# A graph-network layer on one core: the row of scores is spread by two DMAs instead of four transposes

## The chip, the cores and the metric

The kernel runs on one NeuronCore of a Trainium2 chip. The metric is the time of one execution on the device, in microseconds. Three runs of the kernel before took 346.73 to 347.15 us, with a median of 346.89 us.

## The reference, cut to what matters

Sixteen graphs (G = 16) of 512 nodes with 256 features are worked on independently. For each one:

```python
Xw = X @ Wv + bv
sj = Xw @ aw[:d, 0]
si = Xw @ aw[d:, 0]
e = leaky_relu(sj[:, None, :] + si[:, :, None] + ab[0], negative_slope=0.2)
alpha_matrix = A * jnp.exp(e)
transition = alpha_matrix / (jnp.sum(alpha_matrix, axis=-1, keepdims=True) + 1e-12)
for k in range(3):
    H = H + Xk @ Wk[k] + bk[k]
    Xk = transition @ Xk
x = layernorm(x + relu(H), axis=-1)
```

The layer is evaluated from the inside out: with G_k = X Wk, H = G_0 + T (G_1 + T G_2), so the transition matrix T is applied twice, each time to 256 columns. The scores sj and si are two numbers per node and come out of the same product as G_0.

## The kernel before, in words

Every fp32 product is split into three products of reduced-precision parts (high·high, high·low, low·high), so a "product" below is three matmuls per block of 128 source rows. The arrays `xT_hi/xT_lo`, `g2_hi/g2_lo`, `al_hi/al_lo`, `v_hi/v_lo` are such pairs. A graph has four blocks b of 128 nodes, and four parts of the work on TensorE:

- `products_a` (L275): G_1 and G_2 of block b, 6 matmuls of 512 columns into one of two banks of `ps_a`. ScalarE takes them out (`leave_a`, L460, two instructions), VectorE forms the low part of G_2 (`g2_low`, L633), and only then may the bank be written for block b + 2.
- `products_b` (L289): G_0 and the two score columns, 6 matmuls of 258 columns into the one bank `ps_b`. VectorE takes it out into `g0s` (`leave_b`, L624).
- `apply_1` (L338): alpha times G_2, 12 matmuls for each target block into `ps_u[b]`. Two more columns of the right-hand side (L354 to L358, columns 256 and 257) give the row sums.
- `apply_2` (L363): alpha times v, where v = G_1 + (alpha G_2) / rowsum, 12 matmuls for each target block.

alpha is held transposed: partition = source node j, free axis = target node i. `exponential` (L480) needs si of all 512 targets along the free axis, the same in all partitions. `spread_si` (L309) makes that row with four transposes of the broadcast column `g0s[:, b, SI]` into the bank `ps_z`. The leaky relu is exp(max(e, 0.2 e)); the kernel takes exp(0.8 ...) and a row factor f = exp(0.2 sj) apart (`factor`, L470): alpha = max(exp(...), 1) * adj (`times_adj`, L644), and f is put on G_1, G_2 and the row sums: as ScalarE's scale in `leave_a`, as the two extra columns of `g2_hi/g2_lo` (L478, `f_low` L639) and as one more small VectorE step in the chain from row sums to v (`invert_f`, L672).

The order of every engine is written out by hand and synchronised by counting semaphores. All engines run a software pipeline with one step per graph. In the step of graph g, TensorE does (L423 to L438):

```
products_a(g+1: 1,2)  products_b(g+2: 0)  products_a(g+1: 3)  apply_2(g: 0,1,2)
products_b(g+2: 1)    apply_2(g: 3)       products_b(g+2: 2)  apply_1(g+1: 0)
products_b(g+2: 3)    apply_1(g+1: 1)     spread_si(g+2)      apply_1(g+1: 2)
products_a(g+2: 0)    apply_1(g+1: 3)
```

ScalarE's step (L561) is: `leave_a` 0, `v_high` 0, `leave_a` 1, `v_high` 1, `leave_a` 2 and 3, `alpha_high` 0 and 1 for graph g + 1; the layer norm of graph g - 1; then `factor`, `split_x` and the four `exponential` of graph g + 2, and the first deviations of graph g. VectorE's step (L763) has the matching `g2_low`, `v_low`, `times_adj`, `alpha_low`, `hidden`, `leave_b`, `residual` in an order of its own, with `times_adj` half 0 of graph g + 2 near its end. SyncE's queue issues three loads for each graph (L166 to L177): xT (512 KB), adj (1 MB) and x (512 KB), each after a wait for its buffer. ScalarE's queue issues the store of the result (L521).

Of the kernel before, what the change touches and what calls it, by code (L numbers as in the profile page):

```python
# [28 lines left out]
ALU = mybir.AluOpType  # L29
# [11 lines left out]
def build(nc, xT, adjT, x, WvT, a_bv, ab, Wk, bk, out):  # L41
# [22 lines left out]
    with ExitStack() as ctx:  # L64
# [16 lines left out]
        c_col = sb("c_col", [P, 1])  # L81
# [11 lines left out]
        factors = [sb(f"factors{u}", [P, NB, 2]) for u in range(PAR)]  # L93
        g2_hi = [sb(f"g2_hi{u}", [P, NB, U1], F32R) for u in range(PAR)]
        g2_lo = [sb(f"g2_lo{u}", [P, NB, U1], F32R) for u in range(PAR)]
# [5 lines left out]
        rcp_f = sb("rcp_f", [P, NB])  # L101
# [16 lines left out]
        ps_b = ps("ps_b", [P, 512])  # L118
        ps_z = ps("ps_z", [P, N])
# [11 lines left out]
        stored = [sem(f"stored{u}") for u in range(PAR)]  # L131

# [17 lines left out]
        fh_ready = sem("fh_ready")  # L150
        f_ready = sem("f_ready")
        rcpf_done = sem("rcpf_done")
# [29 lines left out]
        def _(sp):  # L182
# [26 lines left out]
            for u in range(PAR):  # L209
                load_xT(1, u)  # L210
                load_adj(1, u)
                load_x(0, u, first=True)
            with sp.Fori(2, G // PAR, 1) as q:
                for u in range(PAR):
                    load_xT(q, u)
                    load_adj(q, u)
                    load_x(q - 1, u)
            for u in range(PAR):
                load_x(G // PAR - 1, u)
# [16 lines left out]
        def _(pool):  # L236
# [6 lines left out]
            nc.gpsimd.memset(minus_half[:, :], -0.5).then_inc(zeroed, 1)  # L243
            pool.wait_ge(zeroed, 3)
# [48 lines left out]
        def _(pe):  # L293
# [14 lines left out]
            def products_b(g4, u, b, start=False):  # L308
# [19 lines left out]
            def spread_si(g4, u):  # L328

                pe.wait_ge(g0s_ready, done(g4, 4))  # L330
                if not isinstance(g4, int) or g4 > 0:
                    pe.wait_ge(exp_done, g4)
                for b in range(NB):
                    end = nc.tensor.transpose(ps_z[:, b * P:(b + 1) * P],  # L334
                                              g0s[u][:, b, SI:SI + 1].to_broadcast([P, P]), ident[:, :])
                end.then_inc(z_done, 4)

            def apply_1(g4, u, b, after_first=False, sources=range(NB)):  # L338

                if b == 0 and sources[0] == 0:  # L340
                    pe.wait_ge(f_ready, done(g4, 4))
# [8 lines left out]
                for j in sources:  # L350
# [5 lines left out]
                    nc.tensor.matmul(ps_u[:, b, 0:U1], al_hi[u][:, j, cols], g2_lo[u][:, j, :], start=False,  # L356
# [30 lines left out]
            for k in range(KB):  # L387
                for e in range(KB):
                    end = nc.tensor.matmul(ps_z[:, 2 * k:2 * k + 2], wvT[:, e, k * P:(k + 1) * P], a_bv_sb[:, e, 0:2],
                                           start=e == 0, stop=e == KB - 1)  # L390
# [7 lines left out]
            nc.tensor.matmul(ps_b[:, 0:D + 2], ones[0:STEPS, :], bk_ab[:, :], start=True, stop=False)  # L398
            for e in range(KB):
                end = nc.tensor.matmul(ps_b[:, D:D + 2], a_bv_sb[:, e, 2:3].to_broadcast([P, P]), a_bv_sb[:, e, 0:2],  # L400
                                       start=False, stop=e == KB - 1)
# [5 lines left out]
            spread_si(0, 0)  # L407
# [5 lines left out]
            products_b(4, 1, 3, start=True)  # L413
            for b in ALL:
                apply_1(0, 0, b, sources=ALL[:2])
            spread_si(4, 1)
# [3 lines left out]
            with pe.Fori(0, LOOPED, 8) as pair4:  # L420
                for u in range(PAR):
# [13 lines left out]
                    spread_si(g4 + 8, u)  # L435
# [9 lines left out]
            apply_2(LOOPED, 0, 3, bank=ps_b[:, 0:D])  # L445
# [7 lines left out]
        def _(act):  # L453
# [6 lines left out]
            def leave_a(g4, u, b):  # L460
# [5 lines left out]
                f = factors[u][:, b, 0:1]  # L466
                nc.scalar.activation(g2_hi[u][:, b, 0:D], ps_a[:, b % 2, D:WA], ACT.Copy, scale=f)  # L467
                nc.scalar.activation(g1[u][:, b, :], ps_a[:, b % 2, 0:D], ACT.Copy, scale=f).then_inc(g1_ready, 1)  # L468

            def factor(g4, u):  # L470

                act.wait_ge(g0s_ready, done(g4, 4))
                if not isinstance(g4, int) or g4 >= 8:
                    act.wait_ge(v_done, done(g4, -4))
                nc.scalar.activation(factors[u][:, :, :], g0s[u][:, :, D:WB], ACT.Exp, scale=0.25)\  # L475
                    .then_inc(factors_done, 4)
                act.wait_ge(factors_done, done(g4, 4))
                nc.scalar.activation(g2_hi[u][:, :, D:U1], factors[u][:, :, :], ACT.Copy).then_inc(fh_ready, 4)  # L478

            def exponential(g4, u, b):  # L480

                if b == 0:
                    act.wait_ge(z_done, done(g4, 4))
                    if not isinstance(g4, int) or g4 > 0:
                        act.wait_ge(al_ready, g4)
                nc.scalar.activation(alpha[:, b, :], ps_z[:, :], ACT.Exp, scale=-1.0, bias=g0s[u][:, b, SJ:SJ + 1])\  # L486
# [66 lines left out]
            for b in range(NB):  # L553
                exponential(4, 1, b)
# [6 lines left out]
            def step(q, g4, u, first=False, prepare=True, split=True, xT_loads=0, stores=0):  # L561
# [23 lines left out]
            step(0, 0, 0, first=True, xT_loads=32)  # L585
            step(0, 4, 1, xT_loads=48)

            with act.Fori(1, LAST - 1, 1) as q:
                step(q - 1, 8 * q, 0, xT_loads=16 * q + 32, stores=16 * q)
                step(q, 8 * q + 4, 1, xT_loads=16 * q + 48, stores=16 * q)  # L590
            step(LAST - 2, LOOPED - 8, 0, xT_loads=16 * LAST + 16, stores=16 * (LAST - 1))
            step(LAST - 1, LOOPED - 4, 1, split=False, stores=16 * (LAST - 1))
# [3 lines left out]
            v_high(LOOPED, 0, 0)  # L596
            leave_a(LOOPED + 4, 1, 1)
            v_high(LOOPED, 0, 1)
            leave_a(LOOPED + 4, 1, 2)
            alpha_high(LOOPED + 4, 1, 0)  # L600
# [16 lines left out]
        def _(dve):  # L617
# [6 lines left out]
            def leave_b(g4, u, b, start=False):  # L624
# [4 lines left out]
                bank = ps_u[:, b, 0:WB] if start else ps_b[:, 0:WB]  # L629
# [3 lines left out]
            def g2_low(g4, u, b):  # L633
                dve.wait_ge(g1_ready, done(g4, b + 1))
                nc.vector.scalar_tensor_tensor(g2_lo[u][:, b, 0:D], ps_a[:, b % 2, D:WA], factors[u][:, b, 0:1],  # L635
                                               g2_hi[u][:, b, 0:D].bitcast(F32), ALU.mult, ALU.subtract)\
                    .then_inc(g2_ready, 1)

            def f_low(g4, u):  # L639
                dve.wait_ge(fh_ready, done(g4, 4))  # L640
                nc.vector.tensor_tensor(g2_lo[u][:, :, D:U1], factors[u][:, :, :],
                                        g2_hi[u][:, :, D:U1].bitcast(F32), ALU.subtract).then_inc(f_ready, 4)

            def times_adj(g4, u, half, loads=0):  # L644

                dve.wait_ge(exp_done, done(g4, 2 * half + 2))
                if half == 0:
                    dve.wait_ge(adj_loaded[u], loads)
                two = alpha[:, 2 * half:2 * half + 2, :]
                nc.vector.scalar_tensor_tensor(two, two, 1.0, adj_in[u][:, 2 * half:2 * half + 2, :], ALU.max,  # L650
                                               ALU.mult)\
                    .then_inc(alpha_done, 2)
# [19 lines left out]
            def invert_f(g4, u, half):  # L672
                rows = slice(2 * half, 2 * half + 2)
                dve.wait_ge(rcp_done, done(g4, 2 * half + 2))
                nc.vector.tensor_tensor(rcp_f[:, rows], rcp[u][:, rows], factors[u][:, rows, 0], ALU.mult)\
                    .then_inc(rcpf_done, 2)

            def combine(g4, u, half):

                dve.wait_ge(rcpf_done, done(g4, 2 * half + 2))  # L680
                for b in range(2 * half, 2 * half + 2):
                    nc.vector.scalar_tensor_tensor(v[u][:, b, :], ps_u[:, b, 0:D], rcp_f[:, b:b + 1], g1[u][:, b, :],
# [212 lines left out]
```

## Time and profile before

| quantity | value |
|---|---|
| timed runs, median | 346.89 us |
| timed runs, lowest and highest | 346.73 and 347.15 us |
| profiled execution: span from first to last instruction | 347.9 us |
| TensorE busy | 338.1 us |
| VectorE busy | 258.7 us |
| ScalarE busy | 228.8 us |
| GpSimd busy | 48.7 us |
| granted TensorE clock, mean | 0.992 |

The page gives of the profiled execution its span, and no other time of its own. Busy times are unions over the instructions of an engine. Matmuls are pipelined: each lasts longer in the record than the distance to the next one, so TensorE's pace is read from starts. In the chain of waits, which is cut at the releases, the same matmuls stand about 0.17 us later than in the timeline.

### The profile page before, as it was taken

The numbers are of one execution on the slowest core, as the hardware profiler recorded it, in microseconds if no ns is written. First come the engines' busy times: TensorE is split into PE (matmuls) and PEld (weight loads), VectorE is DVE, ScalarE is ACT, GpSimd is POOL, SyncE is SP. The second block draws the span as 40 slices with busy tenths as digits, with TensorE's granted clock in tenths as the row PEclk, the third lists the DMA queues.
The fourth block names the chain that finished last, engine by engine and source line by source line (L and its number), as shares of the span: only waits on it lengthen the run. The fifth ranks groups of instructions, "written<-read, shape, count | busy, mean of one in ns | idle before, by whom it ended". The sixth has DMA issues, their size and how long they took to land.

```text
span 347.9 us, 7339 instructions
## 1 busy us (share of the span) xinstructions
PE 338.1 (97%) x2400; PEld 318.7 (92%) x2400; DVE 258.7 (74%) x620; ACT 228.8 (66%) x500; POOL 48.7 (14%) x137
## 2 busy tenths in 40 slices
PE   8999999999999999999999999999999999999990
PEld 7889999989999998999999899999989999898990
DVE  2366878788777878877787887878788787876863
ACT  4186547586775758667575867757586675758655
POOL 1202001111110111111011111001111100111232
PEclk9999999999999999999999999999999999999996
DMA  8606420707034070703407061340706134011003
GB/s 282 261 2 241 146 99 9 294 0 268 34 129 173 8 294 0 265 37 123 178 4 298 0 257 44 118 183 8 294 0 248 53 119 184 0 60 63 31 33 122
DMA packets 10885, 43.15 MB, mean 124 GB/s; under 512 B 1269, under 2 KB 2552, under 8 KB 8824
## 3 DMA queue, kind: packets, MB, share of 16 engines
q1 hardware_dynamic: 8168, 35.13, 26.6%
q10 hardware_dynamic: 2704, 7.87, 5.7%
q8 instruction: 5, 0.08, 0.1%
q14 instruction: 8, 0.07, 0.1%
HBM read 34.61 MB, written 8.39 MB: 124 GB/s over the span
## 4 chain that ended last, share of the span: by engine, by line
PE 93%; POOL 1%; DVE 1%; ACT 1%; issue 1%; DMA 1%; POOLq 0%; DVEq 0%; ACTq 0%
PE ps_a L302 9%; PE ps_a L303 9%; PE ps_u L354 9%; PE ps_a L304 9%; PE ps_u L358 9%; PE ps_u L356 8%; PE ps_u L370 8%; PE ps_u L369 8%; PE ps_u L371 8%; PE ps_b L323 4%; PE ps_b L324 4%; PE ps_b L322 4%; PE ps_z L334 2%; DMA a_bv_sb<-a_bv_dram 1%; PE ps_u L322 1%
## 5 line engine op out<-in xcount | busy, mean ns | idle before, releaser
L354 PE MATMUL ps_u<-g_hi,al_hi 128*128 128x258 f32 x256 | 73.6, 287 | 0.0
L358 PE MATMUL ps_u<-g_hi,al_lo 128*128 128x258 f32 x256 | 72.2, 282 | 0.0
L356 PE MATMUL ps_u<-g_lo,al_hi 128*128 128x258 f32 x256 | 72.0, 281 | 0.0
L370 PE MATMUL ps_u<-v_lo,al_hi 128*128 128x256 f32 x252 | 71.0, 282 | 0.0
L369 PE MATMUL ps_u<-v_hi,al_hi 128*128 128x256 f32 x252 | 70.9, 281 | 0.0
L371 PE MATMUL ps_u<-v_hi,al_lo 128*128 128x256 f32 x252 | 70.9, 281 | 0.0
L467 ACT ACTIVATE g_hi<-ps_a,factors 128x256 fp32r<-128x256 f32 x64 | 30.5, 477 | 31.6 <-PE ps_a L304 31.1
L302 PE MATMUL ps_a<-w_hi,xT_hi 128*128 128x512 f32 x128 | 51.2, 400 | 0.1
L303 PE MATMUL ps_a<-w_lo,xT_hi 128*128 128x512 f32 x128 | 51.2, 400 | 0.0
L304 PE MATMUL ps_a<-w_hi,xT_lo 128*128 128x512 f32 x128 | 51.0, 399 | 0.0
L356 PEld LDWEIGHTS ps_u<-g_lo,al_hi 128*128 128x128 f32 x256 | 48.6, 190 | 0.7
L354 PEld LDWEIGHTS ps_u<-g_hi,al_hi 128*128 128x128 f32 x256 | 48.4, 189 | 0.7
L358 PEld LDWEIGHTS ps_u<-g_hi,al_lo 128*128 128x128 f32 x256 | 48.3, 189 | 0.0
L369 PEld LDWEIGHTS ps_u<-v_hi,al_hi 128*128 128x128 f32 x252 | 47.4, 188 | 0.6
L370 PEld LDWEIGHTS ps_u<-v_lo,al_hi 128*128 128x128 f32 x252 | 47.4, 188 | 0.6
L371 PEld LDWEIGHTS ps_u<-v_hi,al_lo 128*128 128x128 f32 x252 | 47.4, 188 | 0.0
L650 DVE SCALAR_TENSOR_TENSOR alpha<-alpha,adj_in 128x1024 f32<-128x1024 f32 x32 | 39.2, 1226 | 5.9 <-issue 5.0
L518 ACT ACTIVATE res<-y,shift,rstd 128x256 f32<-128x256 f32 x63 | 34.4, 593 | 11.5 <-POOL shift L277 11.5
L630 DVE TENSOR_TENSOR g0s<-ps_b,bias_row 128x258 f32<-128x258 f32 x56 | 23.7, 424 | 23.7 <-PE ps_b L324 22.2
L475 ACT ACTIVATE factors<-g0s 128x8 f32<-128x8 f32 x16 | 3.4, 211 | 57.4 <-DVE g0s L630 50.3
L486 ACT ACTIVATE alpha<-ps_z,g0s 128x512 f32<-128x512 f32 x64 | 38.7, 685 | 1.6 <-PE ps_z L334 1.6
L635 DVE SCALAR_TENSOR_TENSOR g_lo<-ps_a,factors,g_hi 128x256 fp32r<-128x256 f32 x64 | 30.8, 481 | 11.5 <-ACT g L468 11.5
(81 smaller groups left out, 691.0 us busy)
## 6 DMA issues: line engine op xcount, KB each, us to landing
adj_in<-adjT_dram SPq DMA_DIRECT2D x16, 1024.0 KB, 4.8
x_in<-x_dram SPq DMA_DIRECT2D x16, 512.0 KB, 5.5
xT_in<-xT_dram SPq DMA_DIRECT2D x15, 512.0 KB, 6.3
out_dram<-res ACTq DMA_DIRECT2D x14, 512.0 KB, 2.8
w_raw<-Wk_dram SPq DMA_DIRECT2D x3, 256.0 KB, 4.3
xT_in<-xT_dram ACTq DMA_DIRECT2D x2, 256.0 KB, 4.3
out_dram<-res SPq DMA_DIRECT2D x1, 512.0 KB, 2.6
out_dram<-res SPq DMA_DIRECT2D x2, 256.0 KB, 2.0
```

Of the source, the lines that this page charges most:

```text
L302: nc.tensor.matmul(bank, xT_hi[u][:, k, rows], w_hi[:, k, 0:WA], start=k == 0, stop=False)
L303: nc.tensor.matmul(bank, xT_hi[u][:, k, rows], w_lo[:, k, 0:WA], start=False, stop=False)
L304: end = nc.tensor.matmul(bank, xT_lo[u][:, k, rows], w_hi[:, k, 0:WA], start=False, stop=k == KB - 1)
L354: nc.tensor.matmul(ps_u[:, b, 0:U1], al_hi[u][:, j, cols], g2_hi[u][:, j, :], start=j == 0, stop=False)
L356: nc.tensor.matmul(ps_u[:, b, 0:U1], al_hi[u][:, j, cols], g2_lo[u][:, j, :], start=False, stop=False)
L358: end = nc.tensor.matmul(ps_u[:, b, 0:U1], al_lo[u][:, j, cols], g2_hi[u][:, j, :], start=False, stop=j == NB - 1)
L369: nc.tensor.matmul(bank, al_hi[u][:, j, cols], v_hi[u][:, j, :], start=j == 0, stop=False)
L370: nc.tensor.matmul(bank, al_hi[u][:, j, cols], v_lo[u][:, j, :], start=False, stop=False)
L371: end = nc.tensor.matmul(bank, al_lo[u][:, j, cols], v_hi[u][:, j, :], start=False, stop=j == NB - 1)
L486: nc.scalar.activation(alpha[:, b, :], ps_z[:, :], ACT.Exp, scale=-1.0, bias=g0s[u][:, b, SJ:SJ + 1])\
L518: nc.scalar.activation(res[u][:, b, :], y[u][:, b, :], ACT.Identity, bias=shift[:, b:b + 1], scale=rstd[:, b:b + 1]).then_inc(res_ready, 1)
L650: nc.vector.scalar_tensor_tensor(two, two, 1.0, adj_in[u][:, 2 * half:2 * half + 2, :], ALU.max, ALU.mult)\
```

## The change

The row of si of a graph is no longer made by TensorE, except for graph 0. SyncE writes the column (4 numbers from each of 128 partitions, 512 elements of 4 bytes) to a DRAM tensor `si_rows[u]`, waits until it has landed, and reads it back as one row broadcast to 128 partitions (256 KB) into `si_wide[u]`. On SyncE's queue this stands between the load of xT and that of adj. ScalarE's `exponential` reads `si_wide` and moves from the end of the step to the beginning of the next one, among `leave_a` and `v_high`; `times_adj` half 0 moves from the end of VectorE's step to behind `v_low`. The row factor goes into `times_adj` as the other side of the maximum, which is now done per block of 128 partitions x 512; `invert_f`, `f_low` and the copy of the factors are gone, the row sum columns of `g2_hi` are a constant 1, and the low part has 256 columns. `ps_b` has two banks, the second in place of `ps_z`.

```diff
+            def spread_si(q, u, loads, first=False):
+                sp.wait_ge(g0s_ready, done(8 * q + 4 * u, 4))
+                sp.dma_start(si_rows[u].rearrange("(b p) -> p b", p=P), g0s[u][:, :, SI],
+                             allow_slow_non_contiguous=True)                    .then_inc(si_row_stored[u], 16)
+                sp.wait_ge(si_row_stored[u], loads)
+                if not first:
+                    sp.wait_ge(exp_done, done(8 * q + 4 * u, -4))
+                sp.dma_start(si_wide[u][:, :], si_rows[u:u + 1, :].to_broadcast([P, N])).then_inc(si_spread[u], 16)
+
             with sp.Fori(2, G // PAR, 1) as q:
-                for u in range(PAR):
-                    load_xT(q, u)
-                    load_adj(q, u)
-                    load_x(q - 1, u)
+                load_xT(q, 0)
+                spread_si(q - 1, 1, 16 * q)
+                load_adj(q, 0)
+                load_x(q - 1, 0)
+                load_xT(q, 1)
+                spread_si(q, 0, 16 * q)
+                load_adj(q, 1)
+                load_x(q - 1, 1)
...
-                    pe.wait_ge(g0s_ready, done(g4, b))
+                    pe.wait_ge(g0s_ready, done(g4, b - 1))
...
-                bank = ps_u[:, b, 0:WB] if start else ps_b[:, 0:WB]
+                bank = ps_u[:, b, 0:WB] if start else ps_b[:, b % 2, 0:WB]
...
-                if b == 0 and sources[0] == 0:
-                    pe.wait_ge(f_ready, done(g4, 4))
...
-                    nc.tensor.matmul(ps_u[:, b, 0:U1], al_hi[u][:, j, cols], g2_lo[u][:, j, :], start=False,
+                    nc.tensor.matmul(ps_u[:, b, 0:D], al_hi[u][:, j, cols], g2_lo[u][:, j, :], start=False,
...
-                    spread_si(g4 + 8, u)
...
+                if b == 0 and not first:
+                    act.wait_ge(si_spread[u], spreads)
+                    act.wait_ge(al_ready, g4)
+                wide = ps_b[:, 0, :] if first else si_wide[u][:, :]
+                nc.scalar.activation(alpha[:, b, :], wide, ACT.Exp, scale=-0.8, bias=g0s[u][:, b, SJ:SJ + 1])\
...
                 leave_a(g4 + 4, 1 - u, 0)
                 v_high(g4, u, 0)
+                exponential(g4 + 4, 1 - u, 0, spreads)
+                exponential(g4 + 4, 1 - u, 1)
                 leave_a(g4 + 4, 1 - u, 1)
                 v_high(g4, u, 1)
+                exponential(g4 + 4, 1 - u, 2)
                 leave_a(g4 + 4, 1 - u, 2)
+                exponential(g4 + 4, 1 - u, 3)
                 leave_a(g4 + 4, 1 - u, 3)
...
+                for b in (2 * half, 2 * half + 1):
+                    nc.vector.scalar_tensor_tensor(alpha[:, b, :], alpha[:, b, :], factors[u][:, b, 0:1],
+                                                   adj_in[u][:, b, :], ALU.max, ALU.mult).then_inc(alpha_done, 1)
...
-            def invert_f(g4, u, half):
...
                 v_low(g4, u, 0)
                 v_low(g4, u, 1)
+                times_adj(g4 + 4, 1 - u, 0, adj_loads)
                 g2_low(g4 + 4, 1 - u, 2)
                 times_adj(g4 + 4, 1 - u, 1)
```

## Rows read from the trace of the kernel before

**Rows 1.** The page: busy time by engine, and granted clock in 40 slices.
```profile
PE 338.1 (97%) x2400; PEld 318.7 (92%) x2400; DVE 258.7 (74%) x620; ACT 228.8 (66%) x500; POOL 48.7 (14%) x137
...
PEclk9999999999999999999999999999999999999996
```

**Rows 2.** Waits, whole span: who waited for whom, us in total, times, longest.
```profile
PEld ps_a L302 <- DVE g_lo L635: 0.5, 1, 0.5
```

**Rows 3.** Groups by line and shape: busy us, mean ns of one, idle before.
```profile
L356 PE MATMUL ps_u<-g_lo,al_hi 128*128 128x258 f32 x256 | 72.0, 281 | 0.0
...
L675 DVE TENSOR_TENSOR rcp_f<-rcp,factors 128x2 f32<-128x2 f32 x32 | 5.2, 161 | 3.3
```

**Rows 4.** Chain that ended last, in order of time: start us, us, what.
```profile
109.94 0.44 PE ps_z L334 x4
...
110.50 0.12 PE ps_u L356
...
111.81 0.23 PE ps_a L302
...
130.28 0.44 PE ps_z L334 x4
...
313.31 0.44 PE ps_z L334 x4
```

**Rows 5.** Timeline of TensorE, one step: start us, duration us, instruction.
```profile
114.50 0.39 PE L302 MATMUL ps_a<-w_hi,xT_hi 128*128 128x512 f32 x1
...
118.02 0.39 PE L302 MATMUL ps_a<-w_hi,xT_hi 128*128 128x512 f32 x1
```

**Rows 6.** Timeline of VectorE, same step.
```profile
116.98 0.48 DVE L635 SCALAR_TENSOR_TENSOR g_lo<-ps_a,factors,g_hi 128x256 fp32r<-128x256 f32 x1 [0.37 <-ACT g L468]
117.38 1.28 DVE L688 TENSOR_TENSOR v_lo<-v,v_hi 128x512 fp32r<-128x512 f32 x2
...
118.98 1.21 DVE L650 SCALAR_TENSOR_TENSOR alpha<-alpha,adj_in 128x1024 f32<-128x1024 f32 x1
...
128.88 0.43 DVE L630 TENSOR_TENSOR g0s<-ps_b,bias_row 128x258 f32<-128x258 f32 x1 [0.57 <-PE ps_b L324]
```

**Rows 7.** Timeline of ScalarE, same step.
```profile
110.48 2.40 ACT L486 ACTIVATE alpha<-ps_z,g0s 128x512 f32<-128x512 f32 x4
112.76 0.52 ACT L508 ACTIVATE res<-y,minus_mean 128x256 f32<-128x256 f32 x1
...
114.72 0.63 ACT L501 ACTIVATE v_hi<-v 128x512 fp32r<-128x512 f32 x1
116.11 0.48 ACT L467 ACTIVATE g_hi<-ps_a,factors 128x256 fp32r<-128x256 f32 x1 [0.75 <-PE ps_a L304]
116.48 0.47 ACT L468 ACTIVATE g<-ps_a,factors 128x256 f32<-128x256 f32 x1
```

**Rows 8.** DMA issues: count, KB each, median us from issue to landing.
```profile
out_dram<-res SPq DMA_DIRECT2D x1, 512.0 KB, 2.6
out_dram<-res SPq DMA_DIRECT2D x2, 256.0 KB, 2.0
wvT<-WvT_dram SPq DMA_DIRECT2D x1, 256.0 KB, 2.7
a_bv_sb<-a_bv_dram ACTq DMA_DIRECT2D x1, 3.0 KB, 3.0
```

**Rows 9.** Tile x_in: landing times of its 512 KB loads.
```profile
DMA to landing us min/median/max: 3.1/5.5/6.4
```

**Rows 10.** Timeline of SyncE's queue, same step.
```profile
120.35 0.33 SPq L191 DMA_DIRECT2D adj_in<-adjT_dram  x1
```

**Rows 11.** Windows of 1 us: busy of five engines, PEclk, DMA share, GB/s.
```profile
127.00:128.00 1.00, 1.00 (x11) 1.00 (x10) 1.00 (x5) 0.00 (x0) 0.00 (x0) 1.00 1.02 410
...
129.00:130.00 1.00, 1.00 (x11) 1.00 (x9) 0.64 (x3) 0.52 (x3) 0.20 (x1) 1.00 0.00 0
```

**Rows 12.** Timelines of TensorE and VectorE in the last step.
```profile
320.89 0.50 PE L302 MATMUL ps_a<-w_hi,xT_hi 128*128 128x512 f32 x1
...
326.65 0.28 PE L354 MATMUL ps_u<-g_hi,al_hi 128*128 128x258 f32 x1
...
320.75 1.28 DVE L688 TENSOR_TENSOR v_lo<-v,v_hi 128x512 fp32r<-128x512 f32 x2
...
325.40 1.21 DVE L657 TENSOR_TENSOR al_lo<-alpha,al_hi 128x1024 fp32r<-128x1024 f32 x1
```

More of the change, by code:

```diff
@@ L93, in build @@
         factors = [sb(f"factors{u}", [P, NB, 2]) for u in range(PAR)]
+        si_wide = [sb(f"si_wide{u}", [P, N]) for u in range(PAR)]
         g2_hi = [sb(f"g2_hi{u}", [P, NB, U1], F32R) for u in range(PAR)]
-        g2_lo = [sb(f"g2_lo{u}", [P, NB, U1], F32R) for u in range(PAR)]
+        g2_lo = [sb(f"g2_lo{u}", [P, NB, D], F32R) for u in range(PAR)]
         alpha = sb("alpha", [P, NB, N])
@@ L131, in build @@
         stored = [sem(f"stored{u}") for u in range(PAR)]
+        si_row_stored = [sem(f"si_row_stored{u}") for u in range(PAR)]
+        si_spread = [sem(f"si_spread{u}") for u in range(PAR)]
         zeroed = sem("zeroed")
@@ L243, in _ @@
             nc.gpsimd.memset(minus_half[:, :], -0.5).then_inc(zeroed, 1)
+            for u in range(PAR):
+                nc.gpsimd.memset(g2_hi[u][:, :, D:U1].bitcast(F32), 1.0).then_inc(ones_ready, 1)
             pool.wait_ge(zeroed, 3)
@@ L388, in _ @@
                 for e in range(KB):
-                    end = nc.tensor.matmul(ps_z[:, 2 * k:2 * k + 2], wvT[:, e, k * P:(k + 1) * P], a_bv_sb[:, e, 0:2],
+                    end = nc.tensor.matmul(ps_b[:, 1, 2 * k:2 * k + 2], wvT[:, e, k * P:(k + 1) * P], a_bv_sb[:, e, 0:2],
                                            start=e == 0, stop=e == KB - 1)
@@ L444, in _ @@
             pe.wait_ge(g0s_ready, 4 * G)
-            apply_2(LOOPED, 0, 3, bank=ps_b[:, 0:D])
+            apply_2(LOOPED, 0, 3, bank=ps_b[:, 0, 0:D])
             for sources in (ALL[:2], ALL[2:]):
@@ L473, in factor, with exponential @@
                 if not isinstance(g4, int) or g4 >= 8:
-                    act.wait_ge(v_done, done(g4, -4))
-                nc.scalar.activation(factors[u][:, :, :], g0s[u][:, :, D:WB], ACT.Exp, scale=0.25)\
+                    act.wait_ge(denom_done, done(g4, -4))
+                nc.scalar.activation(factors[u][:, :, :], g0s[u][:, :, D:WB], ACT.Exp, scale=0.2)\
                     .then_inc(factors_done, 4)
[L477 to L486, printed above, removed]
+            def exponential(g4, u, b, spreads=0):
+                first = isinstance(g4, int) and g4 == 0
+                if b == 0 and first:
+                    act.wait_ge(z_done, 4)
+                if b == 0 and not first:
[3 more added lines that the diff above has]
+                nc.scalar.activation(alpha[:, b, :], wide, ACT.Exp, scale=-0.8, bias=g0s[u][:, b, SJ:SJ + 1])\
                     .then_inc(exp_done, 1)
@@ L628, in leave_b @@
                     dve.wait_ge(h_done, done(g4, b - 7))
-                bank = ps_u[:, b, 0:WB] if start else ps_b[:, 0:WB]
+                bank = ps_u[:, b, 0:WB] if start else ps_b[:, b % 2, 0:WB]
                 nc.vector.tensor_tensor(g0s[u][:, b, :], bank, bias_row[:, :], ALU.add)\
@@ L743, in _ @@
             leave_b(0, 0, 3, start=True)
-            f_low(0, 0)
             g2_low(0, 0, 0)
@@ L756, in _ @@
             alpha_low(0, 0, 1)
-            times_adj(4, 1, 0, 16)
             row_sums(0, 0, 0)
             invert(0, 0, 0)
-            invert_f(0, 0, 0)
             combine(0, 0, 0)
             def step(g4, u, prepare=True, split=True, x_loads=0, adj_loads=0):
-                f_low(g4 + 4, 1 - u)
                 g2_low(g4 + 4, 1 - u, 0)
@@ L822, in _ @@
             v_low(LOOPED, 0, 1)
+            times_adj(LOOPED + 4, 1, 0, 8 * G)
             g2_low(LOOPED + 4, 1, 2)
@@ L840, in _ @@
             invert(LOOPED + 4, 1, 1)
-            invert_f(LOOPED + 4, 1, 1)
             combine(LOOPED + 4, 1, 1)
-            hidden(LOOPED, 0, 3, bank=ps_b[:, 0:D])
+            hidden(LOOPED, 0, 3, bank=ps_b[:, 0, 0:D])
             residual(LOOPED, 0, 3, 8 * G)
```

123 lines of the change are left out of this document (50 added, 73 removed).

## The prediction

> **What bounds the kernel now.** I read the page first: TensorE is busy for 338.1 of 347.9 us, at full granted clock in every slice but the last [rows 1]. Busy alone is weak evidence, because recorded matmuls overlap; so the waits come next. Of TensorE's waits between first and last step there is a single one, 0.5 us on `g2_low` [rows 2], and it lies in the last step. Then the chain of waits: it runs on TensorE from the first transposes to 319 us, and contains all spreads. One spread to the next is 109.94 to 130.28, so a step takes 20.34 us [rows 4]. The pace inside is 0.233 us for 512 columns and 0.119 for 256 or 258 [rows 4]: 24 x 0.233 + 120 x 0.119 = 19.87 us, and with 0.44 for the four transposes 20.31. That is the step: TensorE has no gap to lose, and whatever leaves it shortens the kernel, until something else is late.
>
> **What leaves TensorE.** There are 16 spreads, the last at 313.31 [rows 4]; graph 0 keeps its own. 15 x 0.44 = 6.6 us; from the timeline, the starts around a spread lie 0.43 further apart than without it, so I take 6.45. The low part of `apply_1` loses two of 258 columns in 256 matmuls [rows 3]. A column costs (0.233 - 0.119) / 256 = 0.45 ns, so 256 x 2 x 0.45 ns = 0.23 us. The new step is 20.34 - 0.43 - 0.01 = 19.90 us.
>
> The second bank of `ps_b` takes a wait away that was never late [rows 2]: nothing. The copies of the factors, `f_low` and `invert_f` lie on ScalarE and VectorE, which have idle time in each step: nothing in the loop. `invert_f` stands in the chain from row sums to v; with its hop it is 0.27 us twice, which counts only in the tail, where that chain is followed by the last outputs. The per-block `times_adj` costs at most 0.15 us a pair more than the 1.21 of one of 1024 columns [rows 6]; VectorE has that.
>
> **What could be late: the spread.** This is where the forecast is decided. Let 0 be the start of `products_a` block 1 in a step (114.50 [rows 5]). The last `leave_b` of graph g+2 ends at 128.88 + 0.43 = 129.31, so at +14.81 [rows 6]; nothing of the removed spread lies before it. The round trip starts there and must end before the exponentials of the next step. Its deadline, backwards: `products_a` block 3 starts at 118.02, +3.52 [rows 5]. It needs `g2_low` 1, which takes 0.48 [rows 6] and needs `leave_a` 1, 0.84 (116.11 to 116.95 [rows 7]); with two hand-overs of 0.03 and 0.06, `leave_a` 1 must start by +2.11. Before it now stand two exponentials: four take 2.28 (110.48 to 112.76 [rows 7]), two 1.14 to 1.2. So the first must start by about +0.9. On the other side ScalarE is free for it early: `leave_a` 0 and `v_high` 0 need 0.84 + 0.6 and come sooner than now, since the four exponentials have left the end of the step; `v_high` 0 ends about +0.1. And `leave_a` 1 can't start before +1.6, as its matmuls end +1.4. The spread therefore has 19.9 - 14.81 + 0.9 = 6.0 us, before TensorE loses anything.
>
> What it takes. SyncE issues 0.16 us after the instruction it waits for (118.98 + 1.21 against 120.35 [rows 6, 10]); the two other hand-overs take perhaps 0.12. The second DMA reads 256 KB. A 256 KB store on an idle queue lands in 2.0 us, one of 512 KB in 2.6 [rows 8], the quickest 512 KB load in 3.1 [rows 9]; less 0.6 for half the bytes this gives 2.5, with 2.0 and the crowded 2.7 of wvT [rows 8] as its ends. The first DMA is a form that no row shows: 512 elements of 4 bytes, each a transfer of its own, to DRAM. Its least is the 2.0 of the 256 KB store, which has 128 pieces. Its most comes from the 3 KB load a_bv: 3.0 us for 128 short pieces [rows 8], against a fixed part of 1.4 (2.0 less 0.6 for the bytes); four times as many at that price is 1.4 + 4 x 1.6 = 7.8. I take 2.7, near the store: it is the same direction on an equally quiet queue, while a_bv shared the start with the other loads. DMA traffic of the step is over before the spread: 410 GB/s at 127 to 128, nothing at 129 to 130 [rows 11]. Sum: 0.28 + 2.7 + 2.5 = 5.5 us, ends 4.3 and 10.8. Half a microsecond is left.
>
> Here the Trainium skill speaks against the change. Rows show a fixed part near 1.4 us [rows 8]; DMA: Bandwidth & Descriptors, "Rules for kernel authors", says a strided last dimension "lowers to one descriptor per element", and its section on the anatomy of a DMA gives some 2.0 us fixed plus bytes over 436 GB/s. By the page the two would be an estimated 4.0 + 0.6 us and an unnamed price for 512 descriptors. With 4.6 plus my hand-overs, the spread would be at 4.9 us before that price, and the forecast stands as long as the descriptors cost below 1.1 us.
>
> **What else moves.** On SyncE's queue adj, x and the next xT now stand behind the spread. They were issued from +5.85 [rows 10]; now at about +18, behind the second DMA. adj is for the graph after the next, x is used some 14 us later and xT 17 us later, against landings of at most 6.4 [rows 9]: covered. The 2 MB of loads start behind the broadcast's own packets in the same queue, so they don't delay it. With `times_adj` half 0 behind `v_low`, VectorE's list from `g2_low` 1 to `alpha_low` 1 grows by 1.3 us; it ends near +11.7 because it waits there for `products_b` 1 anyway, and `apply_1` wants it at +12.7: covered in the loop.
>
> In the last step it is not: `products_b` and `apply_2` 3 don't stand between, and `apply_1` begins 326.65 [rows 12]; its third source is due six matmuls later, 327.37. Counted from 320.75 [rows 12]: `v_low` 1.20, four `times_adj` 2.43, `g2_low` 0.40, `alpha_low` 1.14, `g2_low` 0.40, `hidden` 0.40, `alpha_low` 1.21 end at 327.93, where before it was 325.40 + 1.21 = 326.61. So TensorE waits 0.56 us once, and the two `invert_f` hops give part of it back to the chain behind: net +0.3, between 0 and 0.6.
>
> **The sum.** -6.45 - 0.23 + 0.3 = -6.4 us. The profiled execution's span is 347.9 us and would become 341.5. It stands 1.0 above the median of the timed runs, 346.89; the same difference gives 340.5 us. What of it is sure is the time on TensorE; its own range is 339.6 to 341.6.
>
> **Rivals.**
> *A, the spread comes late and every step waits for it.* Place: the first exponential; price: from the deadline on, the step is the loop spread, two exponentials, `leave_a` 1, `g2_low` 1, and from `products_a` 3 to the last `leave_b`: 19.90 + (T - 6.0), T the round trip. It is felt in 15 steps. The kernel is even with before at 6.4 / 15 = 0.43 over, T = 6.43, and slower beyond. At T = 7.0, the first DMA 4.2 us, 340.5 + 15 = 355.5; at the upper end 10.8, 412. For it: the form is unmeasured, 512 pieces, and 128 reads of one 2 KB row may be slower than a load of distinct rows. Against: quiet queues. T in 6.0 to 6.43 is the mild form: 341 to 346.7, still faster.
> *B, the spread is in time but the order costs.* Two exponentials before `leave_a` 1 leave 0.5 us before TensorE waits; if `v_high` 0 comes 0.8 late (its v depends on `combine` after `split_x` on VectorE), each step pays 0.3: 340.5 + 4.5 = 345. For it: in the last step the same place already is late by 0.23 [rows 12]. Against: VectorE is rid of a 1.2 us `times_adj` just before `combine`.
> *C, the transposes were hidden*, so that their removal only opens idle time, 346.9. Against: starts, chain and waits agree that TensorE is dense.
>
> **How the numbers follow.** Forecast 0.57; A in its slower form 0.26, in its mild form 0.07; B 0.07; C 0.03. Predicted is the forecast's 340.5. The range goes from 339.6 up to 354, which takes in A up to T = 6.9; about 0.12 is left above and 0.03 below. Faster by over 0.2%, about what a measurement of this kernel tells from no change: 0.57 + 0.07 + 0.07 = 0.71; within 0.2%: 0.03; slower: 0.26.
>
> **What would show it.** Steps 19.9 us apart, with TensorE's only wait in the last step (0.5 to 0.8 us): the forecast. From the last `leave_b` to the first exponential at most 6.0 us: the round trip. A wait of ScalarE for `si_wide` before each exponential, with TensorE waiting at L302 for `g2_low` in every step: A. A wait of TensorE there, with `si_wide` landed earlier: B. Wrong in any case if alpha's low part becomes what `apply_1` waits for in the loop, or if residual waits for x.

## The result: 499.1 us, 44% slower

The changed kernel takes 499.08 us (median of 4 runs, 497.0 to 502.5) against 347.02 us for the kernel before (the three runs of above and a fourth); the ratio is 1.436, 95% interval 1.428 to 1.443. The forecast was 340.5 us, its range ended at 354. The profiled execution took 497.21 us with a span of 495.4 us.

The page of the changed kernel: busy time, share of span, granted TensorE clock in 40 slices (compare [rows 1]).

```profile
span 495.4 us, 7127 instructions
...
PE 368.0 (74%) x2340; PEld 341.3 (69%) x2340; DVE 256.1 (52%) x603; ACT 214.1 (43%) x484; POOL 60.5 (12%) x139
...
PEclk9997959879598795977959789597895978969798
```

TensorE has 60 instructions fewer (15 spreads of 4) and is yet recorded busy for 30 us more, because part of its work ran at the lower clock: a 5 between nines is a slice that went mostly at 1.2 GHz. Its waits tell why (who waited for whom, us in total, times, longest):

```profile
ACT alpha L499 <- DMA si_wide<-si_rows: 135.9, 15, 9.8
PEld ps_a L320 <- DVE g_lo L651: 120.4, 15, 8.7
PE ps_a L320 <- DVE g_lo L651: 117.1, 15, 8.5
```

In [rows 2] the second of these lines, TensorE's weight load waiting for `g2_low`, had one wait of 0.5 us. Now there are 15, one for each graph whose scores go through DRAM, and each is the end of one chain: ScalarE waits for the broadcast row, `leave_a` 1 stands behind it in ScalarE's order, VectorE's `g2_low` 1 needs `leave_a` 1, and `products_a` 3 needs `g2_low` 1. That is rival A's place exactly; only its size is beyond what the range held. The DMA issues with their landing times (compare [rows 8, 9]):

```profile
adj_in<-adjT_dram SPq DMA_DIRECT2D x16, 1024.0 KB, 7.8
...
si_wide<-si_rows SPq DMA_DIRECT2D x15, 256.0 KB, 5.8
...
si_rows<-g0s SPq DMA_DIRECT2D x15, 2.0 KB, 8.1
```

The 2 KB column lands in 8.1 us, later than a megabyte of adj; the broadcast in 5.8. One step in order of time, with lines of VectorE, SyncE's queue, ScalarE, and TensorE before and after its wait.

```profile
174.27 0.43 DVE L646 TENSOR_TENSOR g0s<-ps_b,bias_row 128x258 f32<-128x258 f32 x1 [0.60 <-PE ps_b L342]
174.72 0.38 SPq L193 DMA_DIRECT2D si_rows<-g0s  x1
...
183.17 0.28 PE L342 MATMUL ps_b<-w_hi,xT_lo 128*128 128x258 f32 x1
...
185.06 0.33 SPq L198 DMA_DIRECT2D si_wide<-si_rows  x1
...
189.54 1.33 ACT L499 ACTIVATE alpha<-si_wide,g0s 128x512 f32<-128x512 f32 x2 [9.83 <-DMA si_wide<-si_rows]
...
191.45 0.42 DVE L651 TENSOR_TENSOR g_lo<-ps_a,g_hi 128x256 fp32r<-128x256 f32 x1 [10.09 <-ACT g L480]
...
191.93 0.80 PE L320 MATMUL ps_a<-w_hi,xT_hi 128*128 128x512 f32 x1 [8.48 <-DVE g_lo L651]
...
193.37 0.63 PE L320 MATMUL ps_a<-w_hi,xT_hi 128*128 128x512 f32 x1
193.80 0.63 PE L321 MATMUL ps_a<-w_lo,xT_hi 128*128 128x512 f32 x1
...
194.65 0.41 PE L383 MATMUL ps_u<-v_hi,al_hi 128*128 128x256 f32 x1
194.87 0.41 PE L384 MATMUL ps_u<-v_lo,al_hi 128*128 128x256 f32 x1
...
205.80 0.38 SPq L193 DMA_DIRECT2D si_rows<-g0s  x1
```

The last `leave_b` ended at 174.70, so this round trip took T = 14.84 us, and the step 31.1 us (174.72 to 205.80). It is the longest round trip of the 15: in the others T is 13.8 to 14.8, and in 12 of them the broadcast is issued 8.0 to 8.3 us after the column, where it was 10.34 here. The same stretch in windows of 1 us (busy of PE, PEld, DVE, ACT, POOL; then PEclk, DMA share, GB/s):

```profile
175.00:176.00 1.00, 1.00 (x11) 1.00 (x10) 0.03 (x2) 1.00 (x2) 0.21 (x1) 1.00 0.25 2
...
184.00:185.00 1.00, 0.00 (x0) 0.00 (x0) 0.00 (x0) 0.00 (x0) 0.00 (x0) 1.00 0.00 0
...
187.00:188.00 1.00, 0.00 (x0) 0.00 (x0) 0.00 (x0) 0.00 (x0) 0.00 (x0) 0.53 0.80 160
188.00:189.00 1.00, 0.00 (x0) 0.00 (x0) 0.00 (x0) 0.00 (x0) 0.00 (x0) 0.50 0.82 303
...
194.00:195.00 1.00, 1.00 (x4) 0.81 (x4) 1.00 (x3) 0.11 (x1) 0.00 (x0) 0.50 0.01 4
...
198.00:199.00 1.00, 1.00 (x11) 1.00 (x10) 0.96 (x2) 1.00 (x4) 0.43 (x1) 1.00 0.00 0
```

Two things are to be seen. The column's own packets occupy the DMA engines for a quarter of one microsecond, at 175, and the 2 GB/s of that microsecond are the whole 2 KB; nothing is recorded on the engines until 186. So the 8 to 10 us are not packets that the profile shows being moved, but the time until the write is reported as landed. And TensorE, idle from 183.5 to 191.9, has its clock at half (0.50, the 1.2 GHz level) from 187 on, and works at it until 197: starts of 512-column matmuls lie 0.43 apart, those of 256 columns 0.21, where [rows 4] had 0.233 and 0.119.

That closes the account of a step. By the prediction's loop it is T + 13.9: with 14.84 it is 28.7 us. The matmuls run at the half clock, six of 512 columns and 12 of 256, cost 6 x 0.2 + 12 x 0.095 = 2.3 us more: 31.0 against 31.1 measured. The other steps agree: in the 13 from 53 us on, the part behind T takes 16.0 to 16.5 us, and 13.9 + 2.3 is 16.2. Over the kernel, the 339.0 us span of the run without the column (e4, below) plus 117.1 us of waits plus 15 x 2.3, taking each step's loss to be that of the one worked out, is 491 of 495.4 us.

### The profile page after: what moved, and what is told of

It reads as the page before. It is cut to its first block and busy times, and to the rows that moved or that the text cites. A ratio compares the mean times of both kernels' runs of the same rounds, so it can differ in the third digit from the quotient of the medians.

```text
span 495.4 us, 7127 instructions
## 1 busy us (share of the span) xinstructions
PE 368.0 (74%) x2340; PEld 341.3 (69%) x2340; DVE 256.1 (52%) x603; ACT 214.1 (43%) x484; POOL 60.5 (12%) x139
## 5 line engine op out<-in xcount | busy, mean ns | idle before, releaser
L320 PE MATMUL ps_a<-w_hi,xT_hi 128*128 128x512 f32 x128 | 60.1, 470 | 117.1 <-DVE g_lo L651 117.1
L320 PEld LDWEIGHTS ps_a<-w_hi,xT_hi 128*128 128x128 f32 x128 | 27.8, 217 | 124.7 <-DVE g_lo L651 120.4
L651 DVE TENSOR_TENSOR g_lo<-ps_a,g_hi 128x256 fp32r<-128x256 f32 x64 | 26.9, 420 | 151.4 <-ACT g L480 151.4
L499 ACT ACTIVATE alpha<-si_wide,g0s 128x512 f32<-128x512 f32 x60 | 41.7, 718 | 135.9 <-DMA si_wide<-si_rows 135.9
L370 PE MATMUL ps_u<-g_lo,al_hi 128*128 128x256 f32 x256 | 72.0, 281 | 0.0
L383 PEld LDWEIGHTS ps_u<-v_hi,al_hi 128*128 128x128 f32 x252 | 57.5, 228 | 1.4
L384 PEld LDWEIGHTS ps_u<-v_lo,al_hi 128*128 128x128 f32 x252 | 56.7, 225 | 1.4
L286 POOL TENSOR_SCALAR var_eps<-dev_sum 128x2 f32<-128x2 f32 x32 | 18.7, 584 | 297.4 <-ACT res L521 296.9
L661 DVE SCALAR_TENSOR_TENSOR alpha<-alpha,factors,adj_in 128x512 f32<-128x512 f32 x64 | 45.0, 745 | 0.7 <-ACT alpha L499 0.7
L479 ACT ACTIVATE g_hi<-ps_a 128x256 fp32r<-128x256 f32 x64 | 24.1, 377 | 41.9 <-PE ps_a L322 41.7
```

Source lines behind the costliest of these rows:

```text
L320: nc.tensor.matmul(bank, xT_hi[u][:, k, rows], w_hi[:, k, 0:WA], start=k == 0, stop=False)
L370: nc.tensor.matmul(ps_u[:, b, 0:D], al_hi[u][:, j, cols], g2_lo[u][:, j, :], start=False, stop=False)
L383: nc.tensor.matmul(bank, al_hi[u][:, j, cols], v_hi[u][:, j, :], start=j == 0, stop=False)
L384: nc.tensor.matmul(bank, al_hi[u][:, j, cols], v_lo[u][:, j, :], start=False, stop=False)
L499: nc.scalar.activation(alpha[:, b, :], wide, ACT.Exp, scale=-0.8, bias=g0s[u][:, b, SJ:SJ + 1])\
L661: nc.vector.scalar_tensor_tensor(alpha[:, b, :], alpha[:, b, :], factors[u][:, b, 0:1], adj_in[u][:, b, :], ALU.max, ALU.mult).then_inc(al ...
```

## The experiments

All diffs are against the changed kernel. The theory after the result: the round trip through DRAM is the whole loss, made of a first DMA that is slow by its 512 pieces and a broadcast slowed by the loads behind it; the rest of the forecast stands. The rivals are with each run.

**e1: no spread in the loop**

```diff
-                spread_si(q - 1, 1, 16 * q)
...
+            for u in range(PAR):
+                sp.dma_start(si_wide[u][:, :], x[0:1, 0:2, :].rearrange("g n d -> g (n d)").to_broadcast([P, N])).then_inc(si_spread[u], 16)
```

> The changed kernel without the two DMAs of the spread in the loop: si_wide is loaded once at the start from two rows of x, so alpha is computed from other numbers. Theory: only the round trip made the change slow, and the rest of the forecast holds: steps 19.9 us apart, TensorE waits only in the last step, 340.5 us (340.0 to 341.5). Rival (order): two exponentials ahead of leave_a 1 make TensorE wait at products_a 3 for g2_low in each step, 0.3 us or more: 345 us or more.

Measured: 340.89 to 345.59 us in four runs, median 343.04, ratio 0.989 (0.981 to 0.998); the profiled execution 341.4 us. The median is 1.5 us above the expected range, and no run tells why executions of this kernel lie up to 4.7 us apart. The trace is what decides: between 50 and 310 us TensorE has no wait, and the same holds for e4. So the order of the exponentials makes TensorE wait for nothing.

**e4: the broadcast without the column's write**

```diff
-                sp.dma_start(si_rows[u].rearrange("(b p) -> p b", p=P), g0s[u][:, :, SI],
...
-                sp.wait_ge(si_row_stored[u], loads)
...
+                sp.dma_start(si_wide[u][:, :], x[0:1, 0:2, :].rearrange("g n d -> g (n d)").to_broadcast([P, N])).then_inc(si_spread[u], 16)
```

> The changed kernel without the first DMA: after the wait for g0s the broadcast DMA is issued at once, and reads two rows of x (2 KB) instead of the scores, so alpha is computed from other numbers. The loads stay behind it. Round trip = the second DMA alone. Both theories: it lands in 5.8 us, about at the deadline of 6.0 us: 341 to 347 us. If it lands sooner than 4 us, the DRAM write just before it was what slowed the read.

Measured: 340.87 us (one run). The broadcast lands in 4.6 us (3.7 to 5.2) and not in the expected 5.8, so the round trip of about 4.8 us meets the deadline of 6.0, and ScalarE waits for it 0.5 us in all. Two steps, from issue to issue, are 20.0 us each; the mean from 124 us to the end is 19.97.

```profile
143.98 0.34 SPq L195 DMA_DIRECT2D si_wide<-x_dram  x1
...
163.98 0.34 SPq L195 DMA_DIRECT2D si_wide<-x_dram  x1
...
183.93 0.34 SPq L195 DMA_DIRECT2D si_wide<-x_dram  x1
```

The forecast for a spread that is in time was 340.5 us and 19.9.

**e2: the column in 128 pieces of 16 bytes**

```diff
+                    nc.vector.tensor_copy(si_col[u][:, :], g0s[u][:, :, SI]).then_inc(si_col_done, 4)
...
-                sp.dma_start(si_rows[u].rearrange("(b p) -> p b", p=P), g0s[u][:, :, SI],
...
+                sp.dma_start(si_rows[u].rearrange("(p b) -> p b", b=NB), si_col[u][:, :])\
...
+                wide = ps_b[:, 0, :] if first else si_wide[u][:, :].rearrange("p (i b) -> p b i", b=NB)
```

> The changed kernel, with the score column first copied to a compact [128, 4] tile by VectorE, so that the first DMA writes 128 pieces of 16 bytes instead of 512 of 4. Theory (the first DMA's 8.1 us are its number of small pieces): it lands in about 3 us (2.5 to 4), the round trip falls from 14.2 to about 9.5, and 15 steps shorten by 4.7 us or more: 410 us (395 to 430). Rival (a DRAM write that is waited for costs 8 us whatever its shape): landing stays at 8 us, 495 to 500 us.

Measured: 379.77 us. DMA issues of this run:

```profile
si_wide<-si_rows SPq DMA_DIRECT2D x15, 256.0 KB, 5.1
...
si_rows<-si_col SPq DMA_DIRECT2D x15, 2.0 KB, 1.4
```

The same 2 KB, to the same tensor in another order, from the same engine's queue: 1.4 instead of 8.1 us. A floor of 8 us for any write to DRAM is excluded, and the theory understated the effect (3 us and 410 us were expected). A copy of 0.3 us on VectorE, with the order in DRAM that goes with it, is worth 119 us of the kernel.

**e5: 512 pieces again, but neighbours in DRAM from the same partition**

```diff
-                sp.dma_start(si_rows[u].rearrange("(p b) -> p b", b=NB), si_col[u][:, :])\
+                sp.dma_start(si_rows[u].rearrange("(p b) -> p b", b=NB), g0s[u][:, :, SI],
...
```

(against e2)

> As e2, with the same layout of si_rows (the four numbers of a partition side by side), but read straight from g0s, so again 512 pieces of 4 bytes, whose neighbours in DRAM now come from the same partition. The compact copy is still made and waited for. Theory (the number of pieces): the first DMA lands in about 8 us again, 495 us. Rival (it is where they land: in the changed kernel each 64 bytes of DRAM are written by many partitions, in turn): it lands in 1.4 to 3 us, 380 to 405 us.

Measured: 480.93 us. The DMA issue of the column:

```profile
si_rows<-g0s SPq DMA_DIRECT2D x15, 2.0 KB, 6.5
```

That is 1.5 us sooner than the theory expected and far from the rival's 1.4 to 3. So the cut of the source into 4-byte pieces brings back 5.1 of the 6.7 us between e2 and the changed kernel, and the order in DRAM is left with 1.6. Since the bytes are the same, 512 pieces are also pieces of a quarter of the size; no run tells the number of pieces from their size. In the changed kernel's window above the DMA engines spend 0.25 us on the 512 pieces; what happens to them between leaving the engines and being reported, no run shows.

**e3: the loads ahead of the spread**

```diff
-                load_xT(q, 0)
-                spread_si(q - 1, 1, 16 * q)
-                load_adj(q, 0)
-                load_x(q - 1, 0)
+                load_adj(q, 0)
+                load_x(q - 1, 0)
+                load_xT(q, 1)
+                spread_si(q - 1, 1, 16 * q)
```

> The changed kernel, with adj, x and the next xT issued before the spread instead of behind it; the spread itself is the same. Theory (the second DMA's 5.8 us come from the 2 MB of loads issued right behind it): it lands in about 2.5 to 3 us, 15 steps shorten by 3 us: 445 us (435 to 460). Rival (the 128 reads of one 2 KB row are slow by themselves): it stays at 5 us or more, 480 to 500 us.

Measured: 492.92 us, in the rival's range. The issues of this run:

```profile
si_wide<-si_rows SPq DMA_DIRECT2D x15, 256.0 KB, 4.8
...
si_rows<-g0s SPq DMA_DIRECT2D x15, 2.0 KB, 8.9
```

The broadcast lands 1.0 us sooner than in the changed kernel, the column 0.8 later, so the gain was nearly lost. Most of the theory on the second DMA falls: with nothing behind it, it is still at nearly twice the 2.5 us of the forecast.

**e12: 128 distinct rows**

```diff
-                sp.dma_start(si_wide[u][:, :], x[0:1, 0:2, :].rearrange("g n d -> g (n d)").to_broadcast([P, N])).then_inc(si_spread[u], 16)
+                sp.dma_start(si_wide[u][:, :], x[0, 0:2 * P, :].rearrange("(p two) d -> p (two d)", two=2)).then_inc(si_spread[u], 16)
```

(against e4)

> e4 with one difference: the second DMA reads 128 distinct rows of x (256 KB in a piece) instead of one row 128 times; loads behind it. alpha is computed from other numbers. Theory (4.6 us in e4 are the row that all 128 reads share plus the loads behind): it lands in 3 to 3.7 us. Rival (only the loads behind it): 4.6 us as in e4. Time 341 us in either case.

Measured: 341.9 us. Landing times of si_wide, first e4, then e12:

```profile
DMA to landing us min/median/max: 3.7/4.6/5.2
```

```profile
DMA to landing us min/median/max: 2.4/2.6/3.2
```

The size, the 128 pieces of 2 KB, the queue and the loads behind are the same; one row read 128 times costs 2.0 us more than 128 rows read once, with these 2 MB of loads behind. The forecast's 2.5 was right for a load of distinct rows, and wrong for this broadcast. What the shared row costs with nothing behind it is another matter: e11 below lands such a broadcast in 3.0 us.

**e6, e7, e8: three repairs in combination.** e6 is e2 with e3's order of loads. e7 is e2 with `products_b` 3 (and its `leave_b` on VectorE) ahead of `apply_1` 0. e8 has both.

```diff
                     products_b(g4 + 8, u, 2)
+                    products_b(g4 + 8, u, 3)
                     apply_1(g4 + 4, 1 - u, 0)
-                    products_b(g4 + 8, u, 3)
```

> e2 and e3 together: compact column, loads ahead of the spread. Round trip about 0.3 (copy) + 0.3 + 1.4 + 4.0 = 6.0 us, at the deadline. Theory (the loads behind the broadcast add about 1 us to its 5.1): 341 to 352 us. Rival (the broadcast needs 5 us alone): no better than e2, 370 to 380 us.

> e2, with products_b 3 and its leave_b moved ahead of apply_1 0, so that the scores of the step are complete about 1.15 us earlier; the loads stay behind the spread. The round trip is e2's 7.2 us against a deadline that is 1.15 us later, 7.1: 341 to 348 us by the loop of the prediction. Rival (the step is held by something other than the loop from leave_b 3): 370 us or more.

> Compact column, loads first, products_b 3 early. Round trip 6.0 us against a deadline of 7.1: TensorE waits only in the last step, as in e1 and e4, steps of 19.9 to 20.0 us: 341.0 us (340.3 to 342), 1.7% below the kernel before. Rival (the store of ScalarE's queue, which now meets the first DMA, or the new order delays something): 344 us or more.

Measured: e6 356.64, e7 366.35, e8 357.85 us (354.87 to 361.79; ratio 1.030, 1.024 to 1.035). All three theories miss. The broadcasts land in 3.7, 5.0 and 3.3 us, as expected or sooner, so it is not they. One cause works in every step. ScalarE's exponentials by shape, first of e1, then of e8:

```profile
L496 ACT ACTIVATE alpha<-si_wide,g0s 128x512 f32<-128x512 f32 x60 | 41.9, 725 | 0.0
```

```profile
L510 ACT ACTIVATE alpha<-si_wide,g0s 128x512 f32<-128x512 f32 x60 | 71.9, 1222 | 13.0 <-DMA si_wide<-si_rows 13.0
```

The compact column leaves si in the order of the partitions, and the read with a stride of 16 bytes takes 1222 instead of 725 ns. Two such exponentials stand ahead of `leave_a` 1: the deadline moves forward by 1.0 us. The steps of e6 bear it out: behind T they take 15.1 us each, where 13.9 of the loop, 1.0 for the exponentials and 0.3 for the copy make 15.2, and they last 20.5 instead of 20.0 us.

A second cause works once, in the first spread. With the loads ahead of it, its column stands behind 2 MB that were issued less than 2 us before, and the broadcast can be issued only 6.2 us later (e6; 6.1 in e8):

```profile
22.12 0.33 SPq L191 DMA_DIRECT2D adj_in<-adjT_dram  x1
22.49 0.43 SPq L205 DMA_DIRECT2D x_in<-x_dram  x1
22.96 0.43 SPq L186 DMA_DIRECT2D xT_in<-xT_dram  x1
23.72 0.51 SPq L195 DMA_DIRECT2D si_rows<-si_col  x1
29.88 0.33 SPq L200 DMA_DIRECT2D si_wide<-si_rows  x1
```

That one step takes 26.3 us, which is 6 of the 16 us by which e6 is slower than e4. In e8 the store of ScalarE's queue is issued 0.8 us ahead of the column (151.72 and 152.48), in e6 1.7 us ahead, and the column lands in 2.9 instead of 1.6 us; that the store is the cause was not tested by itself. In e7 it lands in 2.1 us.

**e10: `leave_a` 1 and `v_high` 1 ahead of the exponentials** (against e6)

```diff
                 v_high(g4, u, 0)
+                leave_a(g4 + 4, 1 - u, 1)
+                v_high(g4, u, 1)
                 exponential(g4 + 4, 1 - u, 0, spreads)
                 exponential(g4 + 4, 1 - u, 1)
-                leave_a(g4 + 4, 1 - u, 1)
-                v_high(g4, u, 1)
+                leave_a(g4 + 4, 1 - u, 2)
                 exponential(g4 + 4, 1 - u, 2)
-                leave_a(g4 + 4, 1 - u, 2)
```

> e6 (compact column, loads first), with leave_a 1 and v_high 1 of ScalarE ahead of the exponentials, so that TensorE's products_a 3 no longer hangs on the spread; the strided read of si_wide still makes each exponential 1.2 instead of 0.65 us. Theory (e6 and e8 were held by the two slow exponentials ahead of leave_a 1): the wait of every step goes, steps 20.0 us, only the last step loses 2 us: 343.5 us (341.5 to 345.5). Rival (the alpha chain is late for apply_1): 350 us or more.

Measured: 361.31 us, ratio 1.041 (1.037 to 1.045). The rival held:

```profile
PEld ps_u L378 <- DVE al_lo L681: 14.3, 15, 1.3
PE ps_u L378 <- DVE al_lo L681: 11.3, 15, 1.1
```

No wait of TensorE for `g2_low` is left in the loop, and the spread is in time (ScalarE waits for it once, 1.5 us). Four exponentials of 1.25 us that start behind `v_high` 1 make alpha late for `apply_1`, in each of 15 steps; a step takes 21.0 us.

**e9: the spread alone undone**

```diff
+            def turn_si(g4, u):
+                pe.wait_ge(g0s_ready, done(g4, 4))
+                pe.wait_ge(exp_done, g4)
+                for b in range(NB):
+                    end = nc.tensor.transpose(ps_b[:, 1, b * P:(b + 1) * P],
+                                              g0s[u][:, b, SI:SI + 1].to_broadcast([P, P]), ident[:, :])
```

> The changed kernel with only the spread undone: the four transposes are back on TensorE in their old place and write the second bank of ps_b, products_b has one bank again; the factor in times_adj, the shorter low part and the moved exponentials stay. Theory (nothing but the round trip costs, the transposes are on the path): e1's 341 plus 15 x 0.43 = 347.2 us (346.5 to 348). Rival (the transposes were hidden): 341 to 343 us.

Measured: 348.33 us (median of 10 runs, 347.35 to 351.79), ratio 1.006 (1.003 to 1.009), a little above the expected range. From one set of transposes to the next its timeline has 20.41 us (the mean of 13 steps), and a step of e4 is 19.97: 15 x 0.44 = 6.6 us, so the transposes were on the path at the price worked out. The times agree less closely, as runs of one kernel lie over 4 us apart: 5.3 us between the medians of e9 and e1, 6.46 between their lowest. The rival that the transposes were hidden falls. It also shows that the other parts of the change together gain nothing: with the transposes back a step is 0.08 us longer than the 20.34 of before, and the kernel 0.6% slower.

**e11: one transpose of four columns**

```diff
+                nc.tensor.transpose(ps_b[0:NB, 1, 384:512], g0s[u][:, :, SI], ident[:, :]).then_inc(z_done, 4)
...
+                nc.vector.tensor_copy(si_row[u][:, :], ps_b[0:NB, 1, 384:512]).then_inc(si_col_done, 4)
...
-                sp.dma_start(si_rows[u].rearrange("(b p) -> p b", p=P), g0s[u][:, :, SI],
...
+                sp.dma_start(si_rows[u].rearrange("(b p) -> b p", p=P), si_row[u][:, :])\
```

with the loads as in e3 and ScalarE's order as in e10.

> The column is turned into a [4, 128] tile by one transpose of TensorE (0.11 us a step), copied out by VectorE, written as 4 pieces of 512 bytes, and broadcast back; si_wide is read without a stride. Loads first, late exponentials as in e10. Round trip 0.5 + 0.3 + 1.5 + 3.7 = 6 us from +15.7, so the row is there at +1.8 and the exponentials start at about +3: no wait in the loop. Theory: 341.0 + 15 x 0.11 + 0.6 in the last step = 343 us (341.5 to 344), 1% below the kernel before. Rival (exponentials at +3 make alpha late for apply_1): 348 us or more.

Measured: 343.23 us (12 runs), ratio to the kernel before 0.991, interval 0.988 to 0.994, as expected. It beats both kernels, the one before by 0.9%. Its spread in one step: VectorE's copy, then SyncE's queue, then ScalarE's first two exponentials, which have no wait before them.

```profile
166.55 0.28 DVE L669 COPY si_row<-ps_b 4x128 f32<-4x128 f32 x1 [0.84 <-PE ps_b L368]
...
166.86 0.27 SPq L195 DMA_DIRECT2D si_rows<-si_row  x1
168.05 0.33 SPq L200 DMA_DIRECT2D si_wide<-si_rows  x1
...
173.20 1.33 ACT L517 ACTIVATE alpha<-si_wide,g0s 128x512 f32<-128x512 f32 x2
```

The column is in DRAM 1.2 us after its issue, as 4 pieces of 512 bytes (read from that issue to the next, and the same in 14 of the 15 spreads); the broadcast lands in 3.0 us (median) at 171.1, 2 us before it is wanted. TensorE pays one transpose a step for it: 20.08 us instead of 19.97. Against e10, with the same order on ScalarE and the spread in time in both, the read without a stride takes 726 instead of 1247 ns, and the step 20.08 instead of 21.0 us; that the strided read held the steps of e10 rests on this pair.

## Why the prediction was wrong, point by point

- **What bounds the kernel: right.** TensorE was dense; e9's steps against e4's give 6.6 us for 15 spreads, where 6.45 was worked out. The last step's wait came too: 0.4 us for `alpha_low` and 0.3 for `hidden`, in e1 and e4.
- **Two columns less in the low part: missed.** In e4 the start that follows a low-part matmul comes 119.0 ns after it (mean of 224), before 119.1 (209), for 256 and 258 columns. The 0.23 us did not show. The step is 19.97 instead of 19.90 us; the starts of `apply_2` lie a nanosecond further apart on average (119.5 against 118.5 ns), those of `products_b` nearly as much, with no wait recorded, and no run tells why.
- **The deadline: right.** With a round trip of about 4.8 us (e4) TensorE doesn't wait, and with 14.84 us the loop T + 13.9 gives the step once the clock is added. The loads that moved behind the spread were covered too: in e4 nothing in the loop waits for adj, x or xT.
- **The first DMA: the step that failed.** The bounds were 2.0 to 7.8 us, and 2.7 was taken, "near the store", because direction and quiet queue were the same. It measured 8.1. The nearest row was chosen by direction, where the cut into pieces decides: e5 and e2 differ in nothing else and measure 6.5 and 1.4. The upper end, four times the price of a_bv's pieces, came within 0.3 us of the 8.1, but by luck: by that price 128 pieces land in 3.0 us, and e2's 128 land in 1.4. The cost doesn't grow in proportion to the number, as 4 pieces take 1.2, 128 take 1.4 and 512 take 6.5 or 8.1. The Trainium skill's rule that was weighed there (DMA: Bandwidth & Descriptors, "Rules for kernel authors": one descriptor per element for a strided last dimension) named the danger; the condition set beside it, that the descriptors cost below 1.1 us, is what didn't hold. Its advice to make the last dimension contiguous is e2, and the trace agrees. The 2.0 us fixed that the prediction took from the Trainium skill (DMA: Bandwidth & Descriptors, "Anatomy of one DMA", where it is the fit for DMAs issued from GpSimd) are more than the 1.4 and 1.2 us that whole writes took here, issued from SyncE.
- **The second DMA: its bounds were too narrow.** 2.0 to 2.7 us were taken, all from transfers of distinct rows, and 5.8 was measured. This alone would have broken the forecast: with the first DMA at 2.7 T is 8.8, 2.8 over the deadline. e12 (2.6) confirms the bounds for distinct rows. With the loads behind, the shared row adds 2.0 us (e4, 4.6); taking the loads away from behind it gains 1.0 (5.8 to 4.8, e3) and 1.4 (5.1 in e2 to 3.7 in e6), so "they don't delay it" was wrong for a broadcast. The two effects overlap and don't add up: with nothing behind, the shared row landed in 3.0 us in e11. The form of the column's write comes in as well, by a way that stays open: with nothing behind, the broadcast takes 4.8 us after 512 pieces, 3.3 to 3.7 after 128 and 3.0 after 4, and 1.2 of the 5.8 us go when the column's write is left out (e4). That 128 reads of one row may be slow stood among rival A's reasons, without a price.
- **The clock: not in any term.** Rival A priced a late spread at its lateness. In the step shown the granted clock fell to 0.50 during a wait of 8 us, and 2.3 us more were lost; the mean clock is 0.847, against 0.995 and 0.996 in e1 and e4, which don't wait. With A's formula and the T of the median landings, 0.28 + 8.1 + 5.8 = 14.2, the time is 340.5 + 15 x 8.2 = 463.5; 15 x 2.3 = 34.5 for the clock make 498, against 499.1 measured. The upper end named for A, 412 us, was passed for both reasons: T was 3.4 us over its 10.8 (51 us in 15 steps, nearly all of it the second DMA's), and the clock had no price.
- **The rivals.** A came true, at a chance of 0.26 in its slow form; its place, point of decision and direction were those of the text. B fell with e1, C with e9.

## What to carry to other kernels

Before a small tensor is sent through DRAM, count its contiguous pieces, not its bytes: 2 KB took 8.1 us as 512 pieces of 4 bytes, 1.4 as 128 and 1.2 as 4, and one small copy or transpose on an engine makes the difference. When a latency of unknown size is set against a deadline with half a microsecond to spare, take the range's far end as seriously as its near one, and add what the work behind a long wait loses at the lower clock (2.3 us a step here). A repair that changes a layout moves the cost to whoever reads it: look at that instruction's duration before stacking the next repair on it.

## What the runs showed of the hardware that was not expected

- A write of 512 pieces of 4 bytes keeps the DMA engines busy for 0.25 us and is reported landed after 8.1 us; the same 2 KB in 128 pieces of 16 bytes land in 1.4 us.
- A broadcast that reads one 2 KB row of DRAM 128 times lands 2.0 us later than a read of 128 rows (4.6 and 2.6 us), both with 2 MB of loads issued right behind; with nothing behind it, and its row written in 4 pieces, it landed in 3.0 us.
- ScalarE's exponential of 128x512 fp32 from SBUF takes 1222 ns where it reads with a stride of 16 bytes, against 725 without stride; from PSUM it took 685 in the kernel before.
- In the step shown TensorE is idle from 183.5 to 191.9 us; the granted clock is 1.00 until 187 and 0.50 from then on, also for the dense matmuls from 191.9 to 197.2, which cost 2.3 us more than at 1.00.
